# One half's routing queued ahead of the first expert tiles in a fused transformer layer with eight experts

**Profile.** One profiled execution on the slowest core, in us unless ns is written; L12 is line 12 of the kernel. 1 busy time (PEld: TensorE's weight loads), 2 busy tenths in 40 slices (PEclk: granted clock), 3 DMA queues, 4 the chain that ended last, 5 costly groups with the idle time before them and its releaser, 6 DMA issues.

```text
span 144.0 us, 2845 instructions
## 1 busy us (share of the span) xinstructions
PE 100.8 (70%) x970; PEld 92.3 (64%) x970; DVE 78.4 (54%) x269; ACT 65.4 (45%) x197; POOL 59.6 (41%) x73
## 2 busy tenths in 40 slices
PE   0699974945794003079999999968899999996000
PEld 0689944634683001078899999967599999995000
DVE  0003889659558777703897677910754454840032
ACT  2100036348416013925687767563167667774000
POOL 8901130000000087830000077887787877777500
PEclk9999999995599555556999999999999999999755
DMA  4999999999100011137000011139111034101163
GB/s 111 345 371 359 244 172 155 321 370 358 51 0 5 0 37 56 37 84 212 9 0 0 0 42 37 58 81 269 57 59 55 36 109 132 55 36 59 55 179 113
DMA packets 18413, 17.01 MB, mean 118 GB/s; under 512 B 3168, under 2 KB 14592, under 8 KB 18400
## 3 DMA queue, kind: packets, MB, share of 16 engines
q1 hardware_dynamic: 16352, 13.60, 34.9%
q0 software_dynamic: 1472, 3.03, 5.9%
q10 hardware_dynamic: 576, 0.21, 0.6%
HBM read 11.28 MB, written 5.55 MB: 117 GB/s over the span
## 4 chain that ended last, share of the span: by engine, by line
POOL 22%; PE 22%; issue 18%; DVE 16%; DMA 11%; ACT 6%; SPq 2%; POOLq 1%; DVEq 0%; ACTq 0%
POOL pair_y L340 18%; PE bank L357 7%; PE bank L410 5%; POOL sorted_x L321 4%; DMA x_sb<-in_x_t 4%; ACT hid L658 2%; PE bank L492 2%; DMA x_sb<-sorted_x 2%; DMA sorted_x<-n_sb,dest 2%; DMA v_sb<-pair_y 2%; PE bank L364 2%; PE bank L419 2%; DMA pair_y<-v_sb,ids 2%; DVE spread L789 1%; PE bank L390 1%
## 5 line engine op out<-in xcount | busy, mean ns | idle before, releaser
L658 ACT ACTIVATE hid<-bank,wbuf 128x128 f32<-128x128 f32 x120 | 34.2, 369 | 21.7 <-PE bank L492 21.7
L321 POOL DMA_INDIRECT sorted_x<-n_sb,dest x16 | 16.9, 1055 | 55.2 <-DVE dest L854 30.2
L340 POOL DMA_INDIRECT pair_y<-v_sb,ids x30 | 31.4, 1047 | 9.0 <-issue 7.2
L502 PE MATMUL bank<-wbuf,hid 128*128 128x128 f32 x240 | 31.9, 276 | 0.7 <-ACT hid L658 0.7
L492 PE MATMUL bank<-slots_t,wbuf 128*128 128x128 f32 x240 | 31.9, 277 | 0.6 <-DVE slots_t L891 0.6
L492 PEld LDWEIGHTS bank<-slots_t,wbuf 128*128 128x128 f32 x240 | 29.1, 192 | 1.8 <-DVE slots_t L891 1.8
L502 PEld LDWEIGHTS bank<-wbuf,hid 128*128 128x128 f32 x240 | 29.2, 192 | 1.1 <-ACT hid L658 1.1
L886 DVE COPY wbuf<-experts 128x1028 f32 x30 | 21.3, 717 | 12.4 <-PE bank L502 9.0
L357 PE MATMUL bank<-wtok_sb,x_sb 128*128 128x128 f32 x96 | 12.9, 300 | 5.3 <-DMA x_sb<-in_x_t 5.3
L357 PEld LDWEIGHTS bank<-wtok_sb,x_sb 128*128 128x128 f32 x96 | 12.4, 214 | 5.6 <-DMA x_sb<-in_x_t 5.6
L410 PE MATMUL bank<-spread,v_two 128*32 128x128 f32 x128 | 7.3, 421 | 7.5 <-issue 5.8
(11 more groups left out here) (126 smaller groups left out, 118.3 us busy)
## 6 DMA issues: line engine op xcount, KB each, us to landing
experts<-in_w SPq DMA_DIRECT2D x16, 256.0 KB, 5.7
x_sb<-in_x_t SPq DMA_DIRECT2D x7, 384.0 KB, 7.3
sorted_x<-zeros SPq DMA_DIRECT2D x2, 975.0 KB, 16.5
x_sb<-sorted_x SPq DMA_DIRECT2D x2, 780.0 KB, 5.0
v_sb<-pair_y SPq DMA_DIRECT2D x8, 128.0 KB, 2.5
out_tokens<-hbo_sb SPq DMA_DIRECT2D x8, 64.0 KB, 1.7
pair_y<-v_sb,ids POOLq DMA_INDIRECT x30
x_sb<-sorted_x SPq DMA_DIRECT2D x2, 195.0 KB, 2.6
```

Source lines behind the costliest of these rows:

```text
L321: pool.indirect_dma_start(out=sorted_x[half], out_offset=bass.IndirectOffsetOnAxis(ap=dest[:, half, k, j:j + 1], axis=0), in_=n_sb[:, half ...
L340: pool.indirect_dma_start(out=pair_y[half], out_offset=bass.IndirectOffsetOnAxis(ap=ids[:, half, t:t + 1], axis=0), in_=y_sb[:, half, t], ...
L502: last = nc.tensor.matmul(bank[OUT_BANKS[n % 2]][:, 0:D], hid[:, n % 2, c], wbuf[:, n % RING, W2_AT + c * D:W2_AT + (c + 1) * D], start=(c ...
L658: nc.scalar.activation(hid[:, par, c], bank[HID_BANKS[par]][:, c * P:(c + 1) * P], ACT.Gelu, bias=wbuf[:, buf * ROUND + b, B1_AT + c:B1_AT ...
```

**Starting point.**

| | before |
|---|---|
| device time, median of 3 (us) | 147.25 |
| lowest to highest (us) | 144.59 to 147.33 |
| the profiled execution: time / span (us) | 145.77 / 144.0 |
| TensorE busy (us, share) | 100.8, 70% |
| VectorE busy | 78.4, 54% |
| ScalarE busy | 65.4, 45% |
| GpSimd busy | 59.6, 41% |
| share of GpSimd's result DMAs (line 340) in the chain of waits that ended last | 17.5% |
| share of "issue" in that chain | 18.1% |

**Computes.**

```python
h = patches(x) @ W.T + b                                  # (64, 16, 128)
h = h + attention(layernorm(h), Wq, Wk, Wv, Wo, biases)   # 8 heads of 16
def ffn(x):
    n = layernorm(x) * ln_g + ln_b                        # of a layernorm: ffn gets layernorm(h)
    vals, idx = top_k(n @ w_r.T + b_r, 2)
    gates = softmax(vals)
    hid = gelu(n @ W1[e] + b1[e])                         # for each expert e, 128 -> 512
    y = hid @ W2[e] + b2[e]                               # 512 -> 128
    return x + sum_k gates[k] * y[idx[k]]
out = h + ffn(layernorm(h))
```

**Patch.** In TensorE's queue all of half 1's `project`, `router_rows` and `router` stand ahead of `slots(0)`, and `rank(1)` behind `up(1)`. Half 1's eight masked copies of the attention weights, all on ScalarE before, are five on VectorE and three on ScalarE, and VectorE also makes the plain copy ahead of them. VectorE does this ahead of the first six weight fetches, and `choose(1)` and `place(1)` right behind `twice_rooted(1)`. The first transposed slots are copied by ScalarE instead of VectorE, and half 1's rows are normalised by GpSimd instead of ScalarE.

```diff
--- before.py
+++ after.py
@@ -42,7 +42,7 @@
 RING = 2 * ROUND
 BIAS_BANKS = (0, 2)
 Q_SHARE = 5
-P_SHARE = (5, 0)
+P_SHARE = (5, 5)
 CONSTS = 12
 ROUTE_BANKS = (7, 2)
 TOKEN_AT, FIRST_AT = D, D + 1
@@ -328,8 +328,18 @@
                 hs = slice(half * HG, (half + 1) * HG)
                 nc.gpsimd.tensor_tensor(acc[:, hs], h_sb[:, hs], z_sb[:, hs], ALU.add).then_inc(s_hz, 1)
 
+            def rows_normalised():
+
+                pool.wait_ge(s_roots, 2)
+                for j in range(HG):
+                    g = HG + j
+                    last = nc.gpsimd.tensor_scalar(n_sb[:, g, 0:D], h_sb[:, g], mv[:, j, 0:1], rstd[:, 1, j:j + 1],
+                                                   ALU.subtract, ALU.mult)
+                last.then_inc(s_norm2, 1)
+
             scatter(0)
             base(0)
+            rows_normalised()
             scatter(1)
             base(1)
             for half in range(HALVES):
@@ -545,21 +555,19 @@
             pe.wait_ge(s_p, 2)
             transposes(bank[4], weights_of(1), s_pT)
             weighted(1)
+            project(1)
+            router_rows(1)
+            router(1)
             slots(0)
-            project(1)
             up(0)
             for n in range(1, HALVES * TILES):
                 if n % ROUND == ROUND - 1 and n + 1 < HALVES * TILES:
                     slots(n // ROUND + 1)
                 up(n)
+                if n == 1:
+                    rank(1)
                 down(n - 1)
 
-                if n == ROUND - 1:
-                    router_rows(1)
-                if n == ROUND:
-                    router(1)
-                if n == 2 * ROUND - 1:
-                    rank(1)
                 if n == 4 * ROUND - 1:
                     transpose_gates()
                 if n == 5 * ROUND - 1:
@@ -628,14 +636,19 @@
                 act.wait_ge(s_tr, HALVES + half + 1)
                 nc.scalar.activation(hh_t[:, half], bank[1 + half][:], ACT.Identity).then_inc(s_hht, 1)
 
-            def rows_normalised(half):
-
-                act.wait_ge(s_roots, half + 1)
-                for j in range(HG):
-                    g = half * HG + j
-                    last = nc.scalar.activation(n_sb[:, g, 0:D], h_sb[:, g], ACT.Identity, scale=rstd[:, 1, j:j + 1],
-                                                bias=shift[:, j:j + 1])
+            def rows_normalised():
+
+                act.wait_ge(s_roots, 1)
+                for g in range(HG):
+                    last = nc.scalar.activation(n_sb[:, g, 0:D], h_sb[:, g], ACT.Identity, scale=rstd[:, 1, g:g + 1],
+                                                bias=shift[:, g:g + 1])
                 last.then_inc(s_norm2, 1)
+
+            def slots_transposed(r, buf):
+
+                act.wait_ge(s_st, r + 1)
+                nc.scalar.activation(slots_t[:, buf], bank[SLOT_BANKS[buf]][:, 0:ROUND * P], ACT.Identity,
+                                     scale=cols_sb[:, 2:3], bias=cols_sb[:, 3:4]).then_inc(s_slt, 1)
 
             def gate_tanh(half):
 
@@ -675,13 +688,13 @@
             attended(0)
             copy_scores(1)
             to_router(0)
-            rows_normalised(0)
+            rows_normalised()
             exponentials(1)
             spread_weights(1)
             attended(1)
+            to_router(1)
+            slots_transposed(0, 0)
             expert_round(0, 0, first=True)
-            to_router(1)
-            rows_normalised(1)
             expert_round(1, 1)
             expert_round(2, 0)
             gate_tanh(0)
@@ -806,8 +819,11 @@
                 link(nc.vector.tensor_scalar(var[:, 0], mv[:, :, 1], EPS, None, ALU.add))
                 link(nc.vector.scalar_tensor_tensor(var[:, 1], var[:, 0], EPS, mv[:, :, 1], ALU.mult, ALU.add))
                 inverse_root(var[:], work[:], rstd[:])
-                nc.vector.scalar_tensor_tensor(shift[:], mv[:, :, 0], -1.0, rstd[:, 1], ALU.mult,
-                                               ALU.mult).then_inc(s_roots, 1)
+                if half == 1:
+                    dve.sem_inc(s_roots, 1)
+                if half == 0:
+                    nc.vector.scalar_tensor_tensor(shift[:], mv[:, :, 0], -1.0, rstd[:, 1], ALU.mult,
+                                                   ALU.mult).then_inc(s_roots, 1)
 
             def once_normalised(half):
                 normalise(z_sb, h_sb, half, rstd[:, 0], s_z)
@@ -951,31 +967,30 @@
             twice_rooted(0)
             choose(0)
             place(0)
-            once_normalised(0)
             below_maximum(1)
             over_sum(1)
+            once_normalised(0)
+            spread_weights(1)
             for e in range(EXPERTS):
                 dve.wait_ge(s_w[e], 48)
             dve.wait_ge(s_texp, 1)
             for n in range(RING):
                 fetch(n, n, first=True)
-            dve.wait_ge(s_cols, 16)
-            transposed(0, 0)
             residual(1)
             twice_rooted(1)
+            choose(1)
+            place(1)
+            dve.wait_ge(s_cols, 16)
             transposed(1, 1)
             pair_ids(0)
             once_normalised(1)
             for b in range(ROUND):
                 fetch(RING + b, b)
-            choose(1)
             transposed(2, 0)
-            place(1)
             dve.wait_ge(s_texp, 2)
-            fetch(RING + ROUND, ROUND)
+            for b in range(ROUND):
+                fetch(RING + ROUND + b, ROUND + b)
             transposed(3, 1)
-            for b in range(1, ROUND):
-                fetch(RING + ROUND + b, ROUND + b)
             for b in range(ROUND):
                 fetch(2 * RING + b, b)
             gates(0)
```

**Predicted.** GpSimd's result queue was to start earlier until TensorE's stream set the end: 1.70 + 0.60 + 0.96 + 0.6 - 0.6 = 3.3 us shorter, last DMA 4.5 us earlier. From 147.25 it forecast 142.6 us, range 140.0 to 145.8.

**After the run.** Change in run time: -3.1%.

| | before | after |
|---|---|---|
| device time, median of 21 runs each (us) | 146.12 | 144.85 |
| lowest to highest (us) | 144.59 to 148.5 | 140.25 to 146.83 |
| ratio, 95% interval | | 0.9686 [0.9637, 0.9736]: faster by 3.1% |
| span of the profiled execution (us) | 144.0 | 141.1 |

The ratio compares only the runs within 1.5% of their kernel's quickest, 17 of 21 before and 3 of 21 after (140.25 to 141.35 us), while the medians of all 21 stand 1.27 us or 0.9% apart (144.85 / 146.12 = 0.991).

What follows compares the result with a forecast made beforehand.

Steps and rivals of the forecast that it cites:

- The mechanism: End of kernel: an earlier GpSimd result queue gains only until TensorE's stream is the limit; last result DMA 4.5 us earlier.
- TensorE's lower clock: First tiles: waits of the longer routing chain leave TensorE idle and its clock low; with 5 us of it, 148 us.
- the whole 8 us: GpSimd's queue: scatter forecast nine us earlier, near 74, results near 86 to 126, then catching up with TensorE.
- The forecast's own sum: End of TensorE's stream: about 3.3 us earlier, stated as near 129.4, the last result DMA near 129.9 instead of 134.39.
- the waits between the halves: TensorE between half 0's and half 1's tiles: waits of 1.70 and 0.60 us go, as half 1's slots arrive earlier.
- the router's work: TensorE's stream of tiles: the router's 0.96 us and its transposes, about 0.6 us, leave it.
- the mis-sized term: Ahead of the first tile: it starts some 0.6 us later, behind half 1's residual, router and slot copies in one chain.
- the way to the other side: Routing and first tiles: idle TensorE at the lower clock and a held queue move the stream; with 5 us, 148 us.
- `rank(1)` would hold the queue: TensorE's queue at the first tiles: it waits while VectorE chooses, each us moving the whole stream.

**Why the prediction was right.**

The main cause: GpSimd's queue of 30 result DMAs, which starts only behind half 1's scatter, set the end of the kernel before; the change starts it 7.8 us earlier (87.27 us for 95.11), and TensorE's stream of tiles, shortened by the same change, sets the end instead. Counted from half 0's first scatter, the last DMA starts after 79.95 us for 83.91. Of these 3.96 us, 2.53 are the earlier last result and 1.43 the DMA that now follows it directly. With half 1's scatter held back to its old place and all else as changed, the kernel took 149.32 us (145.71 to 151.99), where the kernel before took 145.5 (144.14 to 146.88); with only the result DMAs held back to near their old start it took 147.47 (145.37 to 149.05), against 146.89 (145.86 to 149.79), and in its trace the last of them came 4.50 us behind the last result although TensorE's stream was as short as in the changed kernel. Either way next to nothing of the gain is left.

The mechanism was forecast; the size came out less surely. The forecast took 4.65 us (3.2%) off 147.25 us, the median of three runs. Over 21 runs each the medians are 146.12 and 144.85 us, 1.27 us apart, and only the three quickest runs of the changed kernel (140.25 to 141.35 us) show the ratio of 0.9686, so that it falls so near the forecast is partly luck. The forecast named TensorE's lower clock as a risk but gave it no term in its sum. It can cost the whole gain: in a trace of the changed kernel with half 1's scatter held back by a few us, GpSimd had room to the end (the last DMA 0.55 us behind the last copy), TensorE's clock was 0.50 from the weighted sums to the 73rd us, and the stretch took 83.91 us, as in the kernel before. That the slower runs of the changed kernel are of this kind is likely, but the only one traced took 142.99 us.

Point by point, in the stretch that begins with half 0's first scatter:

- That GpSimd would stop being the limit before the whole 8 us were gained was right. Half 1's scatter was forecast near 74 us and the results near 86; they began at 75.15 and 87.27, and 1.04 us of either delay is the later first scatter of this trace (51.52 us for 50.48). The last DMA came 2.9 us earlier on the clock of the trace, 3.96 us counted from half 0's first scatter; 4.5 were forecast. (The forecast's own sum, 132.4 less 3.3, gives 129.1 us for the end of the stream and so 4.8, not the 129.4 and 4.5 it states.) The last DMA now starts 0.55 us behind the last copy, for 1.98 before: 1.4 us.
- That TensorE's stream would shorten by the waits between the halves and the router's work was right: 1.70 + 0.60 + 0.96 + 0.6 = 3.9 us were summed, and from the first result to the last it takes 56.96 us for 61.23, 4.3 less (57.54 where the clock was up at its start, 3.7 less).
- That the first tile would start 0.6 us later was the mis-sized term. The first result came 22.44 us behind the scatter, for 20.70: 1.7 us. In the two traces of kernels that differ from the changed one only in what GpSimd waits for (its scatter held back, or its result DMAs), it came at 21.34 and 21.31 us, as the forecast had it. The other 1.1 us are TensorE's clock. At the last result only 0.55 us of them are left (79.40 us, for 78.85 with the result DMAs held back).
- That the first tiles might run at the lower clock was named as the way to the other side, and it happened in part. That `rank(1)` would hold the queue while VectorE chooses did not happen in this trace: VectorE's choices were written by 71.45 us and TensorE came to them at 72.0. Where the clock was up, TensorE came sooner and did wait, 0.29 us for the choices and 0.30 for a copy of slots; so about half of what the higher clock saves there is given back behind it. TensorE in the trace with the result DMAs held back, first tiles:

```profile
67.32 2.05 PE L503 MATMUL bank<-slots_t,wbuf 128*128 128x128 f32 x16 [0.76 <-ACT slots_t L651]
69.67 0.19 PE L461 MATMUL bank<-both,below 128*128 128x40 bf16 x1 [0.29 <-DVE both L853]
...
73.36 1.16 PE L503 MATMUL bank<-slots_t,wbuf 128*128 128x128 f32 x8 [0.30 <-DVE slots_t L908]
```

The clock, from the windows (the stretch and its length; busy us and, in brackets, instructions of PE, PEld, DVE, ACT and POOL; granted clock; DMA share and GB/s): the kernel before, from its weighted sums to the first tiles, and then the changed kernel, in the same stretch and over the first tiles.

```profile
62.10:69.10 7.00, 6.97 (x88) 6.34 (x89) 1.78 (x5) 2.19 (x4) 0.37 (x1) 0.65 0.55 143
66.00:67.00 1.00, 1.00 (x5) 0.73 (x4) 0.28 (x1) 0.98 (x2) 0.00 (x0) 0.51 1.16 328
67.00:68.00 1.00, 1.00 (x11) 1.00 (x10) 0.43 (x2) 0.73 (x1) 0.00 (x0) 1.00 0.23 52
```

```profile
59.20:69.10 9.90, 6.90 (x87) 5.55 (x87) 8.89 (x27) 1.84 (x3) 3.47 (x5) 0.80 0.46 122
70.00:71.00 1.00, 1.00 (x7) 1.00 (x7) 0.97 (x10) 0.89 (x3) 1.00 (x2) 0.51 0.09 16
71.00:72.00 1.00, 1.00 (x6) 0.94 (x6) 0.42 (x3) 0.68 (x3) 1.00 (x2) 0.50 0.00 0
72.00:73.00 1.00, 1.00 (x10) 0.99 (x9) 0.55 (x3) 0.75 (x3) 0.21 (x1) 0.50 0.00 0
73.00:74.00 1.00, 1.00 (x9) 1.00 (x9) 0.84 (x5) 0.43 (x3) 0.00 (x0) 0.78 0.03 8
```

The kernel before had `slots(0)` between the weighted sums and the projection. TensorE was busy for 6.97 of 7.00 us, at the lower of its two levels (1.2 GHz) until about 67, and had the higher one (2.4 GHz) for the tiles. In the changed kernel the residual, router and slots follow one another on three engines, and TensorE is busy for only 6.90 of 9.90 us; here its clock rose, fell back to 0.50 near 70 and returned in the 74th us, so that the first sixteen matmuls took 3.04 us, not 2.05. The Trainium skill, "TensorE: Matmul & The Clock Gate", section "HAM oscillation — how this bites in real kernels", says that waits for DMAs between bursts of matmuls let the clock fall back to the lower level, so that the next burst starts at it. The trace agrees in part: here the four waits ahead of the first tiles were for ScalarE and VectorE, 0.69 to 0.85 us each, and the clock fell once. But with the same order and the same four waits it stayed up in the traces with the scatter held back to its old place and with the result DMAs held back, and it never rose ahead of the tiles in the one with the scatter held back by a few us. So the waits alone do not decide; what does, from run to run, is not shown. The price is: 1.1 us at the first result for the one fall, and 3.6 where the clock was 0.50 over the whole stretch (17.19 us from the weighted sums to the first result, for 13.6).

This also bears on the runs' spread, 140.25 to 146.83 us. The mean granted clock over an execution is 0.92 in the quickest, 0.908 in the next two, and 0.85 in the longest, though one of 144.08 us had 0.898. The kernel before took 143.7 us of span at 0.872, 143.5 at 0.902 and 142.4 at 0.907. That fits a kernel whose end TensorE sets and which shows its clock in the time, while the old one had GpSimd behind it. With idle transposes in the gaps the medians were 142.47 and 142.11 us, for 145.5 and 146.89 of the kernel before beside them. That the whole spread comes from the stretch ahead of the tiles is not shown, and part of it arises ahead of the routing.

The split of the masked copies is worth about 2.9 of the 3.96 us by its start alone: with the copies on ScalarE alone and all else changed, the kernel took 148.98 us, 2.3% [1.4%, 3.2%] more than the kernel before. In its trace the weighted sums begin 2.88 us later, counted from half 0's first scatter, and the clock was at 0.50 until the 77th us, which cost most of the rest. Whether the longer wait for the copies kept the clock down, or it would have been low anyway, is not shown.

GpSimd's normalisation cost nothing: its four instructions took 3.15 us, for 1.64 on ScalarE before, but ended at 72.21 while the slots that the scatter also needs were written at 74.4.

**What to carry to other kernels.**

Where two queues run nearly level, price the change on both: starting one queue 8 us earlier was worth about 4 in the traces, up to the point at which the other becomes the limit. Work pulled out of a dense stream into a chain ahead of it can open gaps there, and the engine may then enter the stream at its lower clock; look at the granted clock at the start of the stream, not only at the order. And count a stage from a mark inside the trace, since the stages ahead of it differ by microseconds from run to run.

**What was not expected of the hardware.**

One indirect DMA issue on GpSimd, of about 1 us as a rule (mean 1.05), took 3.64 us in two of the traces, each time while VectorE copied expert weights without a pause. VectorE and GpSimd around it, in the kernel with idle transposes also ahead of the weighted sums:

```profile
55.95 0.95 POOL L321 DMA_INDIRECT sorted_x<-n_sb,dest  x1 [0.30 <-issue]
...
57.21 3.64 POOL L321 DMA_INDIRECT sorted_x<-n_sb,dest  x1 [0.30 <-issue]
...
58.23 3.85 DVE L911 COPY wbuf<-experts 128x1028 f32 x6
...
61.16 1.05 POOL L321 DMA_INDIRECT sorted_x<-n_sb,dest  x1 [0.30 <-issue]
```

The Trainium skill, "SBUF — State Buffer", section "SBUF: two separate sides", says that GpSimd cannot write the descriptors of its DMAs while certain VectorE copies hold a pair of ports that both share. The overlap above agrees, but in the changed kernel's own trace the issues beside the same copies took 1.01 to 1.22 us. There it was the copies that took longer, 5.30 us for the six, for 3.85 in both traces with the long issue; what decides it was not tried.
